# Window attention on 8 cores: v rows renumbered token first, turned in 8 pieces of 128 rows, x loaded ahead of v

## What was changed

The rows of `v_sb` were numbered slice first (row = window, slice, token). Now they are numbered token first (row = window, token, slice). One slice of both windows is then every eighth row of `v_sb`, and one DMA moves it: 128 rows of `v_tok` become 16 rows of `v_sb`, 192 KB. There are 8 such pieces for a step, and 3 are in flight. The rows of `v_sb` must meet the columns of the probabilities, so GpSimd's last product writes its result with the columns turned in the same way. SyncE issues both halves of x ahead of the v pieces.

```diff
@@ -52,8 +52,7 @@
 SIDE = WIN * SET_TOK
 STEP_X = 2 * SIDE
 PAIRS = 4
-V_PIECES = WIN * SLICES
-V_FLYING = 4
+V_FLYING = 3
 PARTS = ((0, 0), (1, 0), (0, 1))
 CORNERS = ((0, 0), (1, 1), (0, 1), (1, 0))
 
@@ -231,8 +230,8 @@
 
         def wait_turned(eng, steps):
 
-            for turned in v_turned:
-                wait(eng, turned, 16 * steps * V_PIECES // V_FLYING)
+            for i, turned in enumerate(v_turned):
+                wait(eng, turned, 16 * len(range(i, SLICES * steps, V_FLYING)))
 
         def of_pair(slot, half):
             return 2 * slot + half + 1
@@ -269,20 +268,17 @@
                 sp.dma_start(out[step], y_sb[:, step % 2].rearrange("p a n -> p (a n)")).then_inc(
                     y_stored[step % 2], 16)
 
-            def turn_v(step, first, last):
-
-                if first == 0:
-                    wait_read(sp, ("v", step, LAST_PART["v"]))
-                    if step >= 2:
-                        wait_filled(sp, ("o", TILES * (step - 1) - 1))
-                for piece in range(first, last):
-                    w, s = divmod(piece, SLICES)
+            def turn_v(step):
+
+                wait_read(sp, ("v", step, LAST_PART["v"]))
+                if step >= 2:
+                    wait_filled(sp, ("o", TILES * (step - 1) - 1))
+                for s in range(SLICES):
+                    piece = SLICES * step + s
                     turned = v_turned[piece % V_FLYING]
-                    wait(sp, turned, 16 * ((V_PIECES * step + piece) // V_FLYING))
-                    to = w * L + s * UNIT_TOK
-                    sp.dma_start(v_sb[to:to + UNIT_TOK, step % 2].rearrange("p h a b d -> p h (a b d)"),
-                                 v_tok[w * L:(w + 1) * L, step % 2, s].rearrange("p a b d -> p (a b d)")).then_inc(
-                                     turned, 16)
+                    wait(sp, turned, 16 * (piece // V_FLYING))
+                    sp.dma_start(v_sb[s:P:SLICES, step % 2].rearrange("p h a b d -> p h (a b d)"),
+                                 v_tok[:, step % 2, s].rearrange("p a b d -> p (a b d)")).then_inc(turned, 16)
 
             for ch in range(CHUNKS):
                 if ch >= STAGES:
@@ -294,23 +290,20 @@
                 load_x(step, 1)
             load_residual(0)
             load_residual(1)
-            turn_v(0, 0, V_PIECES)
+            turn_v(0)
 
             for step in range(STEPS):
                 if step + XBUF < STEPS:
                     sp.wait_ge(xn_made, step + 1)
                     load_x(step + XBUF, 0)
+                    load_x(step + XBUF, 1)
                 if step >= 1:
                     if step + 1 < STEPS:
                         if step >= 2:
                             wait_read(sp, ("out", step - 2))
                         load_residual(step + 1)
                 if step + 1 < STEPS:
-                    turn_v(step + 1, 0, V_PIECES // 2)
-                if step + XBUF < STEPS:
-                    load_x(step + XBUF, 1)
-                if step + 1 < STEPS:
-                    turn_v(step + 1, V_PIECES // 2, V_PIECES)
+                    turn_v(step + 1)
                 if step >= 1:
                     wait_read(sp, ("out", step - 1))
                     store_y(step - 1)
@@ -355,14 +348,17 @@
                 pool.tensor_tensor(e_half[:, :, :], e[:, :, 0:L // 2], e[:, :, L // 2:L], ALU.add).then_inc(half_made, 1)
 
             def probabilities(slot, w):
+
                 if not is_slot(slot):
                     return
                 par = slot % 2
                 wait(pool, inv_made, slot + 1)
                 if slot >= 2:
                     wait_filled(pool, ("t", slot - 2))
-                pool.tensor_tensor(probs[:, par, :, w, :], e_sb[:, par, w], row_inv[:, par, w, :, None].broadcast_to(
-                    [P, HEADS, L]), ALU.mult).then_inc(norm_made, 1)
+                pool.tensor_tensor(probs[:, par, :, w, :].rearrange("p h (t s) -> p h t s", s=SLICES),
+                                   e_sb[:, par, w].rearrange("p h (s t) -> p h t s", s=SLICES),
+                                   row_inv[:, par, w, :, None, None].broadcast_to([P, HEADS, UNIT_TOK, SLICES]),
+                                   ALU.mult).then_inc(norm_made, 1)
 
             for step in range(STEPS + 1):
                 slot = TILES * step
```

## The program it belongs to

```python
x = x + attention(_gn(x), Wq, Wkv, Wo, bo, pos_emb)    # x: (4, 192, 192, 64) f32
# attention:
x = jnp.roll(x, shift=(-4, -4), axis=(1, 2))
nw = b * (h // 8) * (w // 8)
x_inp = x.reshape(nw, L, c)                            # L = 64, a plain reshape
q = x_inp @ Wq
k, v = jnp.split(x_inp @ Wkv, 2, axis=-1)
q = q.reshape(nw, HEADS, L, DH) * SCALE                # 8 heads x 64 tokens x 64: a reshape, no transpose
k, v = k.reshape(nw, HEADS, L, DH), v.reshape(nw, HEADS, L, DH)
attn = jax.nn.softmax(jnp.einsum('bhid,bhjd->bhij', q, k) + pos_emb, axis=-1)
out = jnp.einsum('bhij,bhjd->bhid', attn, v).reshape(nw, L, HEADS * DH) @ Wo + bo
```

## Baseline

| What | Value |
| --- | --- |
| time, median of 3 runs | 765.16 us (764.24 to 768.28) |
| the profiled execution's own time | 762.39 us |
| its span, slowest core (core 1) | 760.6 us |
| spans of all cores | 747.0 to 760.6 us |
| mean granted TensorE clock, core 1 | 0.859 |
| shares of the chain that ended last: DMA v_sb<-v_tok, DMA x_in<-x_steps | 24%, 17% |
| DMA queue q1 | 44064 packets, 66.08 MB, 47.9% of 16 engines |
| busy us: PE, ACT, DVE, POOL | 527.0, 424.7, 392.8, 381.7 |

### Its profile

One profiled execution on the slowest core, in us unless ns is written; L12 is line 12 of the kernel. 1 busy time (PEld: TensorE's weight loads), 2 busy tenths in 40 slices (PEclk: granted clock), 3 DMA queues, 4 the chain that ended last, 5 costly groups with the idle time before them and its releaser, 6 DMA issues.

```text
span 760.6 us, 36683 instructions; the slowest of 8 cores (747.0 to 760.6 us)
## 1 busy us (share of the span) xinstructions
PE 527.0 (69%) x16380; PEld 427.1 (56%) x16380; DVE 392.8 (52%) x765; ACT 424.7 (56%) x847; POOL 381.7 (50%) x390
## 2 busy tenths in 40 slices
PE   0067296596587596668765877968859768568986
PEld 0035275476465475556554755846647647457774
DVE  3846256356355365374372644643725536437761
ACT  1056375575566565556645655646646556466753
POOL 0016174474474474455544744735546446456682
PEclk9999798998889988979978977778777799898997
DMA  9935544544545446456445554364354543544451
GB/s 258 311 91 80 92 67 93 78 85 96 76 80 102 74 80 103 56 85 105 69 76 76 80 100 70 82 91 75 79 78 78 94 82 71 105 62 76 99 81 30
DMA packets 45917, 69.73 MB, mean 92 GB/s; under 512 B 6208, under 2 KB 43072, under 8 KB 45760
## 3 DMA queue, kind: packets, MB, share of 16 engines
q1 hardware_dynamic: 44064, 66.08, 47.9%
q10 hardware_dynamic: 1696, 1.31, 0.7%
HBM read 24.90 MB, written 4.72 MB: 39 GB/s over the span
## 4 chain that ended last, share of the span: by engine, by line
DMA 45%; PE 36%; SPq 7%; DVE 5%; issue 5%; ACT 1%; POOL 0%; DVEq 0%; ACTq 0%
DMA v_sb<-v_tok 24%; DMA x_in<-x_steps 17%; PE ring L706 8%; PE ring L754 8%; PE ring L740 8%; SPq L283 7%; PE ring L773 7%; DMA k_sb<-x_ch 4%; DVE s_pos L598 4%; PE ring L693 3%; PE ring L790 1%; DVE stats L546 1%; ACT v_tok L454 0%; DVE w_qkv L542 0%; POOL xs L335 0%
## 5 line engine op out<-in xcount | busy, mean ns | idle before, releaser
L345 POOL TENSOR_TENSOR e_in<-s_pos,row_max 128x512 f32<-128x512 f32 x144 | 148.1, 1043 | 223.5 <-DVE row_max L605 220.0
L754 PE MATMUL ring<-ident,probs 128*128 128x128 f32 x576 | 98.8, 327 | 131.3 <-DVE s_pos L598 130.2
L754 PEld LDWEIGHTS ring<-ident,probs 128*128 128x128 f32 x576 | 78.2, 167 | 143.0 <-issue 136.2
L706 PE MATMUL ring<-xs,w_qkv 64*64 64x192 f16 x4608 | 138.9, 261 | 25.2 <-issue 24.5
L483 ACT ACTIVATE pt_sb<-ring 128x512 f32<-128x512 f32 x144 | 81.0, 608 | 128.7 <-PE ring L754 128.7
L364 POOL TENSOR_TENSOR probs<-e_sb,row_inv 128x512 f32<-128x512 f32 x144 | 147.2, 1043 | 0.8 <-PE ring L773 0.8
L706 PEld LDWEIGHTS ring<-xs,w_qkv 64*64 64x64 f16 x4608 | 109.2, 115 | 43.2 <-issue 41.1
L454 ACT ACTIVATE v_tok<-ring 128x512 f32<-128x512 f32 x144 | 78.1, 597 | 76.3 <-PE ring L693 65.6
L569 DVE TENSOR_SCALAR xn<-x_in,gn_tab 128x768 f32<-128x768 f32 x24 | 16.3, 679 | 185.0 <-DMA x_in<-x_steps 181.3
L740 PE MATMUL ring<-k_sb,q_sb 64*64 64x64 f32 x4608 | 100.3, 244 | 11.6 <-issue 11.2
L740 PEld LDWEIGHTS ring<-k_sb,q_sb 64*64 64x64 f32 x4608 | 93.6, 158 | 24.0 <-issue 23.8
(11 more groups left out here) (38 smaller groups left out, 319.5 us busy)
## 6 DMA issues: line engine op xcount, KB each, us to landing
v_sb<-v_tok SPq DMA_DIRECT2D x384, 96.0 KB
k_sb<-x_ch SPq DMA_DIRECT2D x18, 512.0 KB, 8.4
x_in<-x_steps SPq DMA_DIRECT2D x48, 192.0 KB, 5.6
res<-x_out SPq DMA_DIRECT2D x24, 192.0 KB, 4.7
out<-y_sb SPq DMA_DIRECT2D x24, 192.0 KB, 4.8
w_f<-wkv ACTq DMA_DIRECT2D x2, 256.0 KB, 10.0
w_f<-wq ACTq DMA_DIRECT2D x2, 128.0 KB, 8.2
pos_raw<-pos ACTq DMA_DIRECT2D x2, 128.0 KB, 7.2
```

The costliest lines, as they stand in the source:

```text
L345: pool.tensor_tensor(e_in[:, w], s_pos[:, w], row_max[:, w, :, None].broadcast_to([P, HEADS, L]), ALU.subtract).then_inc(sub_made, 1)
L706: last = mm(banks_of(use)[st][w * DH:(w + 1) * DH, s * SET_TOK:(s + 1) * SET_TOK], w_qkv[r, w_part, col:col + DH], xs[r, step % 2, x_part, ...
L754: last = nc.tensor.transpose(banks_of(use)[half][:, h * P:(h + 1) * P], probs[:, slot % 2, half * HALF + h].rearrange("p w j -> p (w j)"), ...
```

## A guess before measuring

The prediction took VectorE's wait for the late second half of x to bound each iteration. An iteration of about 24.5 us saves 5.9 us, over 21 waits 124 us: 765 - 124 = 641 us, range 605 to 705.

## Measured

New time over old: 0.7687, so faster.

The changed kernel took 589.01 us (median of 4 runs, 585.3 to 594.04); the kernel before, run beside it, took 766.72 us. The ratio is 0.7687, with a 95% interval of 0.7611 to 0.7763: 23% faster.

What follows compares the result with a forecast made beforehand.

Steps and rivals of the forecast that it cites:

- That the wait goes: VectorE's wait for the second half of x, 181.3 us in 21 waits, goes almost wholly, as the load issues earlier.
- How much comes back: Per iteration, 30.4 us falls to about 24.5 us: 5.9 us less, over 21 waits 124 us of the 181 us.
- TensorE's busy time: TensorE is busy 527.0 us, about 21 us a step, next to the 21.8 us left of an iteration without the wait.
- allowance for gaps: The softmax chain across four engines leaves gaps, so an iteration takes about 24.5 us, not 21.8 us.
- The time of a turn: SyncE's queue: eight v pieces of twice the size over 16 rows take 15 to 22 us, against 22.1 us before.
- GpSimd: GpSimd's product, 1043 ns, stays unchanged despite its stride of eight; growth by a third, 49 us, would be mostly hidden.
- The other side: Rival: 192 KB pieces move slower, a turn exceeds 32 us, SyncE's queue sets the iteration, about 800 us; chance of slower 0.07.

## Looking back

### Why the prediction was right in its direction and wrong in its size

**Main cause.** In the kernel before, VectorE waited 181.3 us for the second half of x, which stood in SyncE's queue behind slow v pieces. In the changed kernel that wait is 0, and the span is 177.1 us shorter. That the wait was the bound is shown by taking it away in two independent ways: x ahead of the old pieces, everything else as before, left 8.1 us of it and took 635.08 us (ratio 0.8317 to the kernel before), and the fast pieces with x left in the middle left 16.7 us of it and took 599.67 us (0.7869).

**That the wait goes.** The prediction said that both halves of x would be issued some 20 us earlier and the wait of 8.6 us a step would vanish. Right. It read this as the work of the order alone. The fast pieces matter more: with the order alone the kernel stopped at 635.08 us, with SyncE's queue spending about 20.4 us of each step of 23.8 us on v, and with the fast pieces alone it came to 599.67 us. It takes both to reach 589.01.

**How much comes back: the step that failed.** The prediction forecast 641 us (range 605 to 705), since it let only 124 of the 181 us come back. Its reason was that TensorE is busy 527.0 us, "about 21 us for each of 24 steps" (the division gives 22.0), and that gaps would stretch a step to 24.5 us. The term that failed is TensorE's busy time, taken over from before as if it could not fall. Measured: 472.3 us for the same products, 54.7 us less, which the sum had put at nothing, and a step of 21.7 us. TensorE's idle time fell from 233.6 to 111.2 us, by 122.4 us, so the error of 52 us lies in the busy time. That the idle time alone came so near to the forecast 124 us is in part luck, as that number rests on one step of 30.4 us, where the mean of 19 was 29.7, and on an allowance for gaps that no row gave.

The busy time of before was not a floor, because much of it ran at a lower clock. In one step of the kernel before, TensorE stood idle for 8.40 us behind VectorE's position adds; the rows below it give, for stretches of 2 us, the busy us of each engine (TensorE first), then the granted clock, DMA share and GB/s:

```profile
385.56 1.94 PE L754 MATMUL ring<-ident,probs 128*128 128x128 f32 x8 [8.40 <-DVE s_pos L598]
```

```profile
378.00:380.00 2.00, 0.00 (x0) 0.00 (x0) 0.00 (x0) 0.58 (x2) 0.00 (x0) 1.00 0.58 67
380.00:382.00 2.00, 0.00 (x0) 0.00 (x0) 0.00 (x0) 0.00 (x0) 0.00 (x0) 0.66 0.51 88
382.00:384.00 2.00, 0.00 (x0) 0.00 (x0) 0.47 (x1) 0.00 (x0) 0.00 (x0) 0.50 0.56 81
...
388.00:390.00 2.00, 2.00 (x80) 2.00 (x72) 1.02 (x2) 1.17 (x3) 2.00 (x3) 0.50 0.63 111
390.00:392.00 2.00, 2.00 (x65) 1.11 (x65) 1.61 (x3) 0.59 (x2) 0.99 (x2) 0.78 1.06 189
```

That idle stretch, from about 377 to 385.6 us, comes from VectorE's wait for x. The granted clock fell to 0.50 (that is 1.2 GHz) between 380 and 382 and stayed there until 390, with TensorE busy throughout the last 4 us. The Trainium skill, page "TensorE: Matmul & The Clock Gate", Part 1, says that the array falls to 1.2 GHz after an idle stretch and is given 2.4 GHz again after sustained work; the trace agrees, with 0.50 in and behind the idle stretch and 1.00 elsewhere in that step.

Over the steps of this core (110 to 700 us) 19 of the 20 stretches at 0.50 began while TensorE stood idle or less than 1 us behind (idle stretches of over 1.5 us counted). In the windows of 1 us with a grant of at most 0.55 TensorE was busy for 88.6 us; at full clock that work would take about half, so the half clock cost some 44 us (an estimate from these windows). With the idle stretches filled by 20 idle products and the wait left, such windows fell from 139 to 38. The rest of the 54.7 us is another thing: this core, and cores 0, 4 and 5, also had 120 to 140 us at about 0.81, and the four cores that had at most 10 us of it were busy for 510 to 515 us and not 526 to 527. What brings 0.81 was not settled. The mean clock of the slowest core was 0.86, and it is 0.99 in the changed kernel.

How much of the gain the clock makes by itself isn't shown. The kernel with the idle stretches filled was only 2% faster (762.54 beside 772.54 us), though its mean clock was 0.90 to 0.95 against 0.79 to 0.83. It is no clean proof, since TensorE did 460 products more and the filling brought a grant of 0.81 in place of 0.50. It does show that the clock doesn't stand in for the wait.

**The time of a turn.** The prediction estimated 15 to 22 us for a step's v. Measured: 8.6 us of issue and 3.5 us to land the last piece. It had no theory of what the numbering of the rows does to a transfer, and there it missed the strongest part of the change. Two things were shown:

- Rows eight apart make each packet faster. With 96 KB pieces of 8 rows and x in the middle, spreading the rows alone took 628.71 us, beside 762.08 us for the kernel before, and the queue's mean packet from 132 to 95 ns. With 192 KB pieces of 16 rows and x ahead, putting them on neighbouring rows brought 589.01 to 660.28 us and the packet from 83 to 125 ns.
- Pieces of 16 rows move up to twice the bytes in the same time: on neighbouring rows, eight pieces of 192 KB took 12.2 to 12.6 us, and eight of 96 KB 9.3 and 11.9 us. With 16 rows most often 16 packets were under way at once, with 8 rows most often 8.

A likely mechanism for the first, argued and not shown: the Trainium skill, page "SBUF — State Buffer", section "Door 1: The DMA port swizzle", gives each DMA port eight partitions, chosen by bits 4 to 2 and bit 6 of the partition number. By that map 8 neighbouring rows lie on 2 ports and 16 neighbouring ones on 4 (four rows to a port), while 8 rows eight apart lie on 4 ports and 16 on 8 (two rows to a port). The runs agree with that split: 125 to 132 ns at four rows to a port, 83 to 95 ns at two. For the second, the Trainium skill, page "DMA: Bandwidth & Descriptors", section "Why a DMA increments its semaphore by 16 and not by 1", says that a transfer uses as many engines, at most 16, as divide the slowest dimension of both sides: 8 for 8 rows, 16 for 16. The trace agrees, with 8 and 16 packets under way at once.

**GpSimd.** The prediction took its product as unchanged and said that growth of a third would be mostly hidden. It grew from 1043 to 1350 ns, 29%, and was hidden: with the product put back alone, the kernel took 589.94 us. The Trainium skill, page "GPSIMD Engine Reference", section "Performance pitfalls for Q7 kernels", gives about 50% more, in a program for GpSimd's own cores, for a read with a step over 8 bytes; here one of the two inputs is read at a step of 32 bytes and the product took 29% more, and the measurement decides.

**The other side.** The rival, larger pieces moving slower until SyncE's queue sets the step at 33 us, didn't come. Even on neighbouring rows a turn of eight large pieces took 12 us.

**What is left.** TensorE still stands idle for 51.3 us in the changed kernel because its own instructions come late: 48 stops, 47 of them in the midst of like products, at a distance of 254 products and weight loads or a multiple of it, which is what one of the 129 instruction packets of 16 KB holds, each ending 1.3 to 1.6 us after such a packet had ended. The kernel with large pieces on neighbouring rows has 79 such stops with 90.9 us. This, and 34.7 us more of busy time with much of it at a grant of 0.81, makes up the 77 us between the spans of the two. The prediction had no term for it.

### What to carry to other kernels

A queue that works in order passes the delay of a slow transfer on to the load behind it, so price a late load by what stands ahead of it, and cure both: the place, and the speed of what stands ahead. When a wait is taken away, don't use the busy time of before as the floor of after: ask at which granted clock it was spent, and whether the wait itself brought that clock down. When TensorE stands idle in the midst of like products and the view names nothing, count its products and weight loads between such stops: equal distances point to the loading of its instructions. When a DMA writes few rows of SBUF, try which rows and how many; the mean packet of the queue took 132 or 95 ns by that alone.

### What the runs showed of the hardware

- A granted clock of 0.81, between the two levels of 0.50 and 1.00, was held for long in four kernels: with large pieces on neighbouring rows (core 1, from 246 to 393 us, TensorE busy for 88% of it), with the idle stretch filled, in the kernel before (core 1, between its half-clock stretches from 437 to 595 us), and with the fast pieces and x in the middle. The Trainium skill, page "TensorE: Matmul & The Clock Gate", Part 1, describes a current limiter that takes a whole die to 13/16 of the clock once a third core of it runs dense matmuls; 13/16 is 0.8125, and the trace agrees in the value. In its reach it doesn't agree, and the measurement decides: here the clock went down by pairs of cores. With x in the middle cores 0 and 1 had a mean of 0.94 beside 1.00 on cores 2 and 3 of the same die, and in the kernel before cores 0, 1, 4 and 5 had 0.86 beside 0.89 on the others. The changed kernel, with TensorE busy 81% of the span, ran at 0.99 to 1.00 on all eight cores. What sets the one or the other was not settled.
- Slow packets cost more than the waits that name them. With large pieces on neighbouring rows no wait for a DMA of over 11 us in sum was left on VectorE, ScalarE and TensorE in the steps, yet the kernel took 660.28 us. TensorE's stops for its own instruction packets grew from 51.3 to 90.9 us; on core 7 of both kernels, at mean clocks of 1.00 and 0.98, they were 46.9 and 101.3 us. Each stop ended 1.2 to 2.0 us after an instruction packet had ended.
- VectorE's normalisation of x, the same instruction on the same data, took 679 ns in the mean before and 1368 ns in the changed kernel (961 ns with GpSimd's product put back, 811 ns with the order alone). Before, it started when GpSimd had run dry behind the wait for x; in the step of the changed kernel around 336 us it ran for 1.46 us while GpSimd was on its last product. That the two engines hold each other up fits these numbers, but no run isolated it. It costs VectorE 16.5 us in all, on an engine busy 70% of the span.
